# Offsets seven groups ahead, and the work around the value projection rearranged

**Profiler page.** One profiled execution on the slowest core, in us unless ns is written; L12 is line 12 of the kernel. 1 busy time (PEld: TensorE's weight loads), 2 busy tenths in 40 slices (PEclk: granted clock), 3 DMA queues, 4 the chain that ended last, 5 costly groups with the idle time before them and its releaser, 6 DMA issues.

```text
span 3203.2 us, 78161 instructions
## 1 busy us (share of the span) xinstructions
PE 2712.0 (85%) x22424; PEld 2178.3 (68%) x22424; DVE 2678.0 (84%) x6553; ACT 1790.5 (56%) x3486; POOL 1266.3 (40%) x1829
## 2 busy tenths in 40 slices
PE   1888889999999999999577999799877699979898
PEld 0555556555665556656566888688866588879888
DVE  3788888888888888888657999799966699989898
ACT  0788888888888888888043444233302333433331
POOL 4332323233333333332524444643561444444442
PEclk9999999999999999999888999899989899999999
DMA  7798988798888888887763444344345444444343
GB/s 184 156 158 166 156 162 132 143 142 138 140 141 142 138 143 143 138 140 125 213 204 102 139 141 140 108 145 144 110 148 152 137 138 126 133 119 128 118 121 110
DMA packets 429629, 453.44 MB, mean 142 GB/s; under 512 B 80781, under 2 KB 346397, under 8 KB 428420
## 3 DMA queue, kind: packets, MB, share of 16 engines
q1 hardware_dynamic: 414276, 442.74, 62.0%
q0 software_dynamic: 15168, 8.36, 2.2%
HBM read 294.58 MB, written 156.62 MB: 141 GB/s over the span
## 4 chain that ended last, share of the span: by engine, by line
DVE 20%; issue 9%; DMA 7%; POOL 7%; PE 5%; POOLq 2%; DVEq 1%; ACT 1%; SPq 0%; ACTq 0%
DVE prod L1730 13%; DMA o_sel<-off_out,pos 2%; POOL gath L1312 2%; DMA vring<-vals 2%; DVE tt L1714 2%; POOLq L1319 2%; PE sum_ps L1527 1%; DMA vring<-attended 1%; DVE my L1709 1%; PE sum_ps L1482 1%; DMA keys<-key_out 1%; POOL i_sel L1312 1%; PE sum_ps L1431 1%; DVE x L1741 1%; DVE x L1645 1%
## 5 line engine op out<-in xcount | busy, mean ns | idle before, releaser
L753 ACT ACTIVATE prob<-sbias,nmax 128x256 f32<-128x256 f32 x2048 | 903.9, 501 | 202.8 <-DVE nmax L846 199.4
L846 DVE CUSTOM_DVE_ANT_0 sbias<-s_ps,nbias 128x256 f32<-128x256 f32 x2048 | 767.8, 420 | 212.6 <-PE s_ps L638 201.2
L1730 DVE TENSOR_TENSOR prod<-vring,wt_ps 128x1920 f32<-128x1920 f32 (+3 forms) x512 | 900.5, 1810 | 24.4 <-PE sum_ps L1482 13.6
L1482 PE MATMUL sum_ps<-ident,prod 128*128 128x128 f32 x6400 | 749.3, 274 | 23.5 <-DVE prod L1730 23.2
L651 PE MATMUL pt_ps<-ident,prob 128*128 128x128 f32 x4096 | 645.2, 280 | 140.8 <-ACT prob L753 137.8
L1482 PEld LDWEIGHTS sum_ps<-ident,prod 128*128 128x128 f32 x6400 | 718.3, 141 | 63.3 <-DVE prod L1730 38.4
L651 PEld LDWEIGHTS pt_ps<-ident,prob 128*128 128x128 f32 x4096 | 448.4, 141 | 284.5 <-DVE probT L855 134.3
L1581 ACT ACTIVATE hat<-off,one_col 128x576 f32<-128x576 f32 x128 | 140.3, 1096 | 668.0 <-DVE tt L1714 668.0
L571 POOL CAST parts<-qk 128x1024 bf16<-128x1024 f32 x64 | 66.4, 1037 | 869.0 <-ACT qk L746 869.0
L638 PE MATMUL s_ps<-stack 96*128 96x256 bf16 x2048 | 396.7, 275 | 7.4 <-DMA stack<-parts_dram 6.9
L855 DVE COPY probT<-pt_ps 128x512 f32<-128x512 f32 x512 | 351.8, 687 | 11.9 <-PE pt_ps L651 11.9
(11 more groups left out here) (183 smaller groups left out, 3451.8 us busy)
## 6 DMA issues: line engine op xcount, KB each, us to landing
stack<-parts_dram SPq DMA_DIRECT2D x768, 128.0 KB, 7.6
vring<-vals SPq DMA_DIRECT2D x270, 320.0 KB
parts_dram<-parts SPq DMA_DIRECT2D x64, 768.0 KB, 6.6
off_out<-off SPq DMA_DIRECT2D x64, 432.0 KB, 4.0
strips<-x SPq DMA_DIRECT2D x68, 256.0 KB, 3.6
far_sums<-nothing SPq DMA_DIRECT2D x64, 256.0 KB, 2.1
attended<-on SPq DMA_DIRECT2D x256, 64.0 KB
x<-x SPq DMA_DIRECT2D x64, 256.0 KB, 4.8
```

What stands on the lines that cost most here:

```text
L753: ins = nc.scalar.activation(prob[:, n % 4, half, :], sbias[:, n % SBIAS, half, :], ACT.Exp, bias=nmax[:, n % SBIAS, half:half + 1], scale ...
L846: ins = nc.vector.tensor_tensor_reduce(out=sbias[:, n % SBIAS, half, :], in0=s_ps[:, n % 2, half, :], in1=nbias[:, h, half, :], scale=1.0, ...
L1482: mm = nc.tensor.matmul(sum_ps[:, par, r * H:(r + 1) * H], prod[:, r % 2, dx, dy * C:(dy + 1) * C], ident[:], start=(r + dx + dy == 0), st ...
L1730: nc.vector.tensor_tensor(prod[:, r % 2, first:last].rearrange("p a (t c) -> p (a t) c", c=CG), vring[:, at:at + wide].rearrange("p a (t c ...
```

**Timings so far.**

| what | value |
| --- | --- |
| median of three runs | 3204.65 us (3203.89 to 3208.26) |
| profiled execution, its span | 3204.88 us, 3203.2 us |
| busy over the span: PE, DVE, ACT, POOL | 85%, 84%, 56%, 40% |
| DVE busy, 1760 to 1800 us (groups, image 1) | 39.66 of 40.00 us |
| DVE busy, 1700 to 1740 us (groups 1 and 2, image 1) | 22.46 of 40.00 us |
| value projection, image 1: four column loads issued by SyncE | 4.94 us, from 1649.89 |
| value projection, image 1: `my` and three `tt` on DVE | 1.24 + 3.00 us, from 1651.36 |
| value projection, image 1: weights of group 0 on PE | 0.54 + 3.02 us, from 1660.37 |
| value projection, image 1: PE idle for ACT's normalised rows | 5.77 us, to 1658.51 |
| one normalisation on POOL, on ACT | 0.77, 0.81 us |

**Task.**

```python
x = x + window_attention(_gn(x))               # 2 images, 128 channels, 128 x 128
x = x + _dcnv4(_gn(x))                         # the change acts here

def _dcnv4(x):
    v  = xt @ value_proj_w.T + value_proj_b     # value projection
    om = xt @ offset_mask_w.T + offset_mask_b   # offsets and masks, 8 groups x 9 points
    off, mask = om[..., :2*K], om[..., 2*K:]
    loc_x = px + kx + off[..., 0]
    loc_y = py + ky + off[..., 1]
    # bilinear sample of v at (loc_y, loc_x): four corners, zero outside the image
    out = einsum('nhwkgc,nhwkg->nhwgc', sampled, mask)
    return out @ output_proj_w.T + output_proj_b
```

**Modification.** LEAD goes from 6 to 7, so that offsets, `find_far`, `store_offsets`, `store_found`, `load_keys` and `flags` of a group or epoch come one group earlier against the products; eight instead of seven groups have their offsets made in the value projection. In the value projection the loop starts at step 12 instead of 8. The first four column loads move from step 24 to steps 8 to 11, the hats of group 0 from steps 24 to 26 to steps 9 to 11, its `tap_terms` from step 27 to 11, its first weights from step 30 to 24, and the hats of group 1 from steps 29 to 31 to step 24. GpSimd normalises all of steps 24 to 31, where it alternated with ScalarE. In a group ScalarE normalises for the offsets before the hats, one group later than it did.

```diff
-LEAD = 6
+LEAD = 7
-V_FIRST, V_LAST = 8, 24
+V_FIRST, V_LAST = 12, 24
 AHEAD_OFF = LEAD + 1
...
+        vn_late = sem("vn_late")
...
-                    if isinstance(v, int) and v == V_FIRST - 2:
+                    if isinstance(v, int) and v == EPOCH + 2:
                         load_keys(first_spot(EPOCH - 1))
-                    if isinstance(v, int) and 0 <= v - EPOCH < V_FIRST - EPOCH:
+                    if isinstance(v, int) and 0 <= v - EPOCH < LEAD:
                         store_offsets(first_spot(v - EPOCH))
-                    if isinstance(v, int) and 0 <= v - V_LAST < LEAD - (V_FIRST - EPOCH):
-                        store_offsets(first_spot(v - V_LAST + V_FIRST - EPOCH))
-                    if isinstance(v, int) and v == V_LAST:
-                        for n in range(2):
-                            sp.wait_ge(vrow_out[n], count(b * (4 * GROUPS) + 16))
-                            sp.sem_inc(sp_passed, 1)
-                        for n in range(ATTS):
-                            load_column(n, n, b * LOADS[n % 2] + n // 2)
+                    if isinstance(v, int) and V_FIRST - ATTS <= v < V_FIRST:
+                        n = v - V_FIRST + ATTS
+                        if n == 0:
+                            for first in range(2):
+                                sp.wait_ge(vrow_out[first], count(b * (4 * GROUPS) + 16))
+                        load_column(n, n, b * LOADS[n % 2] + n // 2)
...
-                                            ALU.mult, ALU.add).then_inc(vn_ready[1], 1)
-
-                for v in range(1, GROUPS, 2):
+                                            ALU.mult, ALU.add).then_inc(vn_ready[1] if v < V_LAST else vn_late, 1)
+
+                for v in (*range(1, V_LAST, 2), *range(V_LAST, GROUPS)):
                     normalise(v)
...
-                    pe.wait_ge(vn_ready[par], count(b * (GROUPS // 2) + turn * (VROWS // 2) + slot // 2 + 1))
+                    if isinstance(v, int) and v >= V_LAST:
+                        pe.wait_ge(vn_late, count(b * (GROUPS - V_LAST) + v - V_LAST + 1))
+                    else:
+                        pe.wait_ge(vn_ready[par], count(b * (V_LAST // 2) + turn * (VROWS // 2) + slot // 2 + 1))
...
-                        if v == GROUPS - 2:
+                        if v == V_LAST:
                             weights(0, 0)
...
                     if s.has(LEAD):
                         read_offsets(s.on(LEAD))
+                    if s.has(LEAD + 1):
+                        normalise(s.on(LEAD + 1).q, (s.place + LEAD + 1) % 2, b * GROUPS + s.q + LEAD)
                     if s.has(2):
                         hats(s.on(2))
                     if s.has(-LAG):
                         read_sums(s.on(-LAG).q, (s.place - LAG) % RING_S)
-                    if s.has(LEAD + 2):
-                        normalise(s.on(LEAD + 2).q, (s.place + LEAD + 2) % 2, b * GROUPS + s.q + LEAD + 1)
...
-                    if slot % 2 == 0:
+                    if slot % 2 == 0 and (not isinstance(v, int) or v < V_LAST):
...
-                        if V_LAST <= v < V_LAST + 3:
-                            hats(first_spot(0), range(2 * (v - V_LAST), 2 * (v - V_LAST) + 2))
-                        if GROUPS - 3 <= v:
-                            hats(first_spot(1), range(2 * (v - GROUPS + 3), 2 * (v - GROUPS + 3) + 2))
+                        if V_FIRST - 3 <= v < V_FIRST:
+                            hats(first_spot(0), range(2 * (v - V_FIRST + 3), 2 * (v - V_FIRST + 3) + 2))
+                        if v == V_LAST:
+                            hats(first_spot(1))
...
-                normalise(LEAD + 1, (LEAD + 1) % 2, b * GROUPS + LEAD)
...
-                        if v == V_FIRST - 1:
+                        if v == 2 * EPOCH - 1:
                             flags(first_spot(EPOCH - 1))
                         if v == V_LAST + 1:
                             read_counts(first_spot(0))
-                        if v == V_LAST + 3:
+                        if v == V_FIRST - 1:
                             tap_terms(first_spot(0))
```

**Outcome.** The kernel now needs 1.3% less time.

The changed kernel takes 3165.65 us, the median of four runs (3152.57 to 3166.54), against 3205.59 us for the kernel before beside it: a ratio of 0.9866, 95% interval 0.9843 to 0.9890. The runs lie at two levels: one at 3152.57 us, the profiled execution, and three from 3165.11 to 3166.54 us. What makes them is part of the study.

The account below looks back on a forecast made before the run. VectorE was taken to limit the groups, stopped by far samples. About 40 us from later waits, 1 or 2 us per image at first epochs and as much for find_far made some 44 us: 3160 us, range 3146 to 3186.

Parts of the forecast that it names:

- about 43 us in three later waits: VectorE's idle time for keys at three later epochs, about 43 us, should nearly vanish, a gain of about 40 us.
- the other four: Of seven VectorE waits for keys, two inside the value projections, about 4 us each, and two first epochs', about 16 us each.
- keys ahead of load_far, and the rounds a group earlier: Keys load a group before SyncE stands at load_far; GpSimd's rounds can begin one group, 20 us, earlier.
- The forecast's rival: Rounds hold later epochs, TensorE waits as long for far sums, steps 8 to 11 cost 5 us per image: about 3215 us.
- 1 or 2 us for each image: Gain at each image's first epoch, whose rounds still begin only when the value projection has ended: 1 or 2 us.
- as much for the `find_far` that leaves the groups: One find_far moves out of the groups, counted as a gain of 1 or 2 us for each image.
- I count that as nothing: Value projection: PE's idle 5.77 us goes, column loads, tap_terms and a find_far come at steps 8 to 11; net nothing.

**Why the prediction was right.**

Forecast were 3160 us (3146 to 3186) and a gain from the far samples; measured were 3165.65 us, a ratio of 0.9866 (0.9843 to 0.9890).

**The main cause.** The far samples of four groups, an epoch, are gathered and scatter-added by GpSimd in rounds, whose sums TensorE needs in `turn`. With the lead of 7 GpSimd starts an epoch's rounds one group, about 20 us, earlier. In the kernel before, four later epochs, those with four or five rounds, ended too late and stopped VectorE, which limits the groups, for 22.00 + 12.34 + 12.82 + 8.25 = 55.4 us; in the changed kernel 7.3 us is left of that. With everything of the change kept but the counts read a group later, so that the rounds start where they did, the waits were 52.3 us and the kernel took 3200.26 us (0.9988, 0.9970 to 1.0007). With the lead alone it took 3168.22 us (0.9878, 0.9843 to 0.9912).

**The step "about 43 us in three later waits".** By their timeline lines they were 22.00, 12.82 and 8.25 us, 43.1 in sum. Right, though it was worked out from sums and estimates of the other four.

**A fourth wait was missed.** At image 1's last epoch VectorE stood idle for 12.34 us behind TensorE, which waited for far sums. No keys follow the last epoch, so a count of waits for keys doesn't have it. The row of `prod` on the page before has it: of the 24.4 us of idle before `prod`, 13.6 us were ended by TensorE's sums.

```profile
L1730 DVE TENSOR_TENSOR prod<-vring,wt_ps 128x1920 f32<-128x1920 f32 (+3 forms) x512 | 900.5, 1810 | 24.4 <-PE sum_ps L1482 13.6
```

**The mechanism "keys ahead of load_far, and the rounds a group earlier".** Only its second half saves time; the early keys are needed for it, but alone they saved nothing. Before the change VectorE's waits were named after the keys because `flags` came just ahead of the place where it would have stopped anyway: with the keys early and the rounds late, the same stops were named after `size`, which needs offsets that TensorE makes behind `turn`. The late rounds hold SyncE at `load_far` and TensorE at `turn`, and VectorE stops by either way: at the epoch with five rounds it stopped some 5.6 us behind TensorE in the kernel before and in the one with the late rounds. The forecast's rival, 3215 us because the rounds and not the keys hold the later epochs, was right about the cause; its time was wrong, because the rounds themselves came earlier.

**The first epoch, "1 or 2 us for each image", and as much for the `find_far` that leaves the groups.** The waits of 33.30 us became 32.38 us: 0.5 us for each image. The first epoch's rounds start when the value projection has ended, which the lead doesn't move. No run here shows the share of `find_far` by itself.

**The value projection, "I count that as nothing".** Right in sum. From an image's first keys to GpSimd's first round it took 41.8 and 41.3 us before and 41.6 and 41.4 us in a profile of the changed kernel. It is a balance of two parts: the lead without the rearrangement took 45.8 and 45.5 us there, the rearrangement without the lead 39.6 and 39.2 us, and the latter alone made the kernel 0.9986 (0.9973 to 0.9998) of its time.

**What the sum lacked on the other side.** At the end of image 1 VectorE's last tap terms, `my` and three `tt`, meet GpSimd's residual additions for image 2. They did so before the change (additions from 2333 us on) as after it (from 2298 us on). Before, the two took turns, and the four instructions took 7.68 us. In the profile of a run at the lower level of the changed kernel (3146 to 3153 us, three of eight runs) they took 7.55 us. In that of a run at the upper level (3164 to 3167 us, five of eight) `my` alone took 18.68 us, 17.6 more than its median of 1.05, and the four took 21.68 us. So some 14 us of the gain is given back at the upper level, if its other runs are like the profiled one. With the additions held back until those tap terms were done, five runs lay at 3142.56 to 3150.45 us, median 3146.39. Why the long form comes in most runs with the lead of 7, and in none of the profiles with the rounds at their old start, wasn't shown.

That the forecast came within 6 us is in part luck. The later waits brought 48.1 us (55.4 less the 7.3 left) where 40 was counted, the first epochs and `find_far` had 4 us in the sum and the waits at the first epochs gave 0.9, and the 14 us at the end of image 1 was in no term.

**What to carry to other kernels.**

When a wait is named after a transfer, ask what the queue that issued it was standing at: here the keys were late because far sums were late, and moving the keys alone saved nothing. The slack of an engine off the critical path is best read as start to deadline: rounds that had 62.8 us and needed 77.8 were mended, all but 7.3 us of wait, by 20 us of lead, while the first epochs, whose start didn't move, gained 0.9 us in sum. And when such an engine gets done earlier, look at what it begins next and whom that meets: GpSimd's additions held up one VectorE instruction for 17.6 us in the profile of an upper run. Only an instruction's longest duration showed it, as the held instruction counts as busy.

**What the runs showed of the hardware.**

A VectorE instruction that reads two SBUF tiles (`my` from `hat` and `mf`, median 1.05 us) and GpSimd additions that read SBUF (1.27 us each) get in each other's way. In four profiles, that of the kernel before among them, they took turns: `my` took 1.42 to 1.94 us, the three `tt` behind it 5.98 or 5.99 us in place of 2.99, and in the changed kernel 27 additions took 36.60 us. In two others, one of the changed kernel and one with the lead alone, `my` took 18.68 and 18.74 us: it was kept out for some 17.6 us, the time of about 14 additions (17.6 / 1.27), until GpSimd ran out of input, and the 26 additions took 31.96 and 31.94 us, 1.23 us each. `prod`, which reads its weights from PSUM, ran at its usual length beside the same additions (six in 10.46 us, as without them). What decides between the two ways wasn't shown.

The Trainium skill's page "SBUF — State Buffer", section "Who interferes with whom", says that a VectorE instruction with two SBUF inputs contends with a GpSimd instruction that reads SBUF, and that one with at most one SBUF input, outside the 2-port performance modes, does not: the trace agrees, by the 18.68 us of `my` and the 10.46 us of six `prod`. The Trainium skill's page "SBUF — State Buffer" also says, in its section "Summary: rules for kernel authors", that the second to issue waits until the first finishes. By that rule, as an estimate, `my` would have waited for one addition, 1.27 us at most; here the 17.6 us measured decide: the wait can last for many instructions that follow each other without a gap.
